# Long VectorE operations cut into pieces, later node rows, sixteen transfers in flight, and biases read from PSUM in a two-layer graph network

## What was changed

Six edits. The node rows are loaded by the ranking's loader, behind the edges, instead of in the setup block, which waited for them. Four long VectorE operations of the first block (the scans over the sorted columns, the one-hot of tiles, the subtraction and the product over the queries) are issued in pieces, and so is the one-hot diagonal of the attention. The two scatters and three gathers keep sixteen transfers in flight in four parts of four; the first gather's buffer grows from 8 to 16 tiles. The experts' output biases are added tile by tile, behind each chunk, from a copy in PSUM.

```diff
         @block.sync
         def _(sp):
-            sp.dma_start(c.X[:, 0:T - 1, :], ...).then_inc(load_sem, 16)
-            sp.wait_ge(zero_sem, 1)
-            sp.dma_start(c.X[0:LAST, T - 1, :], ...).then_inc(load_sem, 16)
-            sp.wait_ge(load_sem, 32)
...
+    def load(self, sp, rows=False):
         sp.dma_start(self.key[:], e.key).then_inc(self.key_in, 16)
         sp.dma_start(self.val[:], e.val).then_inc(self.loaded, 16)
         sp.dma_start(self.pay[:], e.payload).then_inc(self.loaded, 16)
+        if rows:
+            sp.dma_start(c.X[:, 0:T - 1, :], ...).then_inc(c.rows_loaded, 16)
+            sp.wait_ge(c.tail_zeroed, 1)
+            sp.dma_start(c.X[0:LAST, T - 1, :], ...).then_inc(c.rows_loaded, 16)
...
-            run = seen[:, s, :, :].rearrange("p t j -> p (t j)")
-            ch.then(dve.tensor_tensor_scan(run, gate[:].rearrange("p t j -> p (t j)"), run, 0.0, ALU.mult, ALU.add))
+            for lo in range(0, T, SCAN_PIECE):          # SCAN_PIECE = 3
+                hi = min(lo + SCAN_PIECE, T)
+                run = seen[:, s, lo:hi, :].rearrange("p t j -> p (t j)")
+                op = dve.tensor_tensor_scan(run, gate[:, lo:hi, :].rearrange("p t j -> p (t j)"), run, 0.0,
+                                            ALU.mult, ALU.add)
+            ch.then(op)
...
-        ch.then(dve.tensor_tensor(hot_tile[:], ... [P, J, T] ..., ALU.is_equal))
+        for lo in range(0, J, TILE_PIECE):              # TILE_PIECE = 16, J = 256
+            op = dve.tensor_tensor(hot_tile[:, lo:lo + TILE_PIECE, :], ..., ALU.is_equal)
...
-        dve.tensor_tensor(qh, qh, by_head(q_max), ALU.subtract).then_inc(q_shift, 1)
+        for lo, hi in spans:                            # two tiles of 25 each
+            op = dve.tensor_tensor(qh[:, lo:hi], qh[:, lo:hi], by_head(q_max, lo, hi), ALU.subtract)
+        op.then_inc(q_shift, 1)
...
-        dve.tensor_tensor(qh, qh, by_head(q_sum), ALU.mult).then_inc(q_ready, 1)
+        for lo, hi in spans:
+            op = dve.tensor_tensor(qh[:, lo:hi], qh[:, lo:hi], by_head(q_sum, lo, hi), ALU.mult)
+        op.then_inc(q_ready, 1)
...
-            h, turn = (j - begin) % RING // HALF, (j - begin) // RING        # RING = 8, HALF = 4
+            h, turn = (j - begin) % FLIGHT // HALF, (j - begin) // FLIGHT    # FLIGHT = 16
...
-    e.rows_in = c.sb(ctx, f"rows_{e.name}", [P, RING, width])
+    e.rows_in = c.sb(ctx, f"rows_{e.name}", [P, FLIGHT, width])
...
-            k = t % RING
-            if k % HALF == 0:
-                pool.wait_ge(used, t // HALF + 1)
+            k = t % FLIGHT
+            if t >= FLIGHT and k % HALF == 0:
+                pool.wait_ge(used, (t - FLIGHT) // HALF + 1)
...
-        dve.tensor_tensor(from_hot[:], ... [P, T, P] ..., ALU.mult).then_inc(diag_ready, 1)
+        for t in range(T):
+            op = dve.tensor_scalar(from_hot[:, t, :], c.ident[:], er.from_row[:, t:t + 1], None, ALU.mult)
+        op.then_inc(diag_ready, 1)
...
+        bias_room = lambda x: c.bank[:, 6, x % 2 * D:x % 2 * D + D]
+        biased = 0
         for k, (lo, hi) in enumerate(cuts):
             chunk(k, lo, hi)
-            if k in BIAS_BEHIND:                        # {2: 0, 5: 1, 8: 2}
-                x = BIAS_BEHIND[k]
+            if k == 0:
                 dve.wait_ge(b2_in, 16)
-                dve.wait_ge(y_done, (x + 1) * T)
-                ch.then(dve.tensor_tensor(y[:, x, :, :], y[:, x, :, :], b2[:, x:x + 1, :].to_broadcast([P, T, D]), ALU.add))
+            for at in range(biased, (EXP_BEHIND[k] + 1) * CHUNK_TILES):
+                x, t = at // T, at % T
+                dve.wait_ge(y_done, at + 1)
+                if t == 0:
+                    ch.then(dve.tensor_copy(bias_room(x), b2[:, x, :]))
+                dve.tensor_tensor(kept(x, t), kept(x, t), bias_room(x).rearrange("p (k d) -> p k d", k=KD), ALU.add)
+                biased = at + 1
...
-        dve.wait_ge(y_done, EXPERTS1 * T)
-        for k in range(KD):
-            half = c.xT[:, k, :].rearrange("p (t d) -> p t d", d=P)
-            ch.then(dve.tensor_tensor(half, half, b2[:, last_x:EXPERTS1, k * P:(k + 1) * P].to_broadcast([P, T, P]), ALU.add))
```

More of the change, by code:

```diff
@@ L37 @@
 HALF = RING // 2
+FLIGHT = 16
+PARTS_IN_FLIGHT = FLIGHT // HALF
 BODY_GROUPS = RING * P // GROUP
@@ L125, in stage_setup @@
     c.breaths = 0
-    load_sem = c.sem(ctx, "setup_loaded")
+    c.rows_loaded = c.sem(ctx, "node_rows_loaded")
     const_sem = c.sem(ctx, "constants_made")
-    zero_sem = c.sem(ctx, "tail_zeroed")
+    c.tail_zeroed = c.sem(ctx, "tail_zeroed")
     with ExitStack() as s, nc.Block() as block:
@@ L131, in stage_setup @@
         c.part_i = c.sb(s, "part_i", [P, 1], I32)
[L133 to L136, removed]
-            sp.wait_ge(zero_sem, 1)
-            sp.dma_start(c.X[0:LAST, T - 1, :], c.a["x"][(T - 1) * P:N, :]).then_inc(load_sem, 16)
-            sp.wait_ge(load_sem, 32)
         @block.vector
         def _(dve):
-            dve.memset(c.X[:, T - 1, :], 0.0).then_inc(zero_sem, 1)
+            dve.memset(c.X[:, T - 1, :], 0.0).then_inc(c.tail_zeroed, 1)
         @block.gpsimd
@@ L231, in __init__ @@
         self.past_summed = c.sem(ctx, f"past_summed_{e.name}")
-    def load(self, sp):
-        e = self.e
+    def load(self, sp, rows=False):
+        c, e = self.c, self.e
         sp.dma_start(self.key[:], e.key).then_inc(self.key_in, 16)
@@ L237, in load @@
         sp.dma_start(self.pay[:], e.payload).then_inc(self.loaded, 16)
+        if rows:
+            sp.dma_start(c.X[:, 0:T - 1, :], c.a["x"][0:(T - 1) * P, :].rearrange("(t p) d -> p t d", p=P))\
+              .then_inc(c.rows_loaded, 16)
+            sp.wait_ge(c.tail_zeroed, 1)
+            sp.dma_start(c.X[0:LAST, T - 1, :], c.a["x"][(T - 1) * P:N, :]).then_inc(c.rows_loaded, 16)
         sp.wait_ge(self.empty, 1)
@@ L372, in _ @@
     def _(sp):
-        r.load(sp)
+        r.load(sp, True)
         meet(sp, met, met_n)
@@ L615, in _ @@
         ch.then(dve.tensor_copy(tile[:], low_i[:]))
-        ch.then(dve.tensor_tensor(hot_tile[:], c.iota[:, 0:T].rearrange("p (o t) -> p o t", o=1).to_broadcast([P, J, T]),
-                                  tile[:].rearrange("p (j o) -> p j o", o=1).to_broadcast([P, J, T]), ALU.is_equal))
-        dve.sem_inc(consts, 1)
+        some = [P, TILE_PIECE, T]
+        for lo in range(0, J, TILE_PIECE):
+            op = dve.tensor_tensor(hot_tile[:, lo:lo + TILE_PIECE, :],
+                                   c.iota[:, 0:T].rearrange("p (o t) -> p o t", o=1).to_broadcast(some),
+                                   tile[:, lo:lo + TILE_PIECE].rearrange("p (j o) -> p j o", o=1).to_broadcast(some),
+                                   ALU.is_equal)
+        op.then_inc(consts, 1)
         ch.then(dve.memset(gate[:], 1.0))
@@ L695 @@
 KEY_BITS = 12
+TILE_PIECE = 16
+SCAN_PIECE = 3
 START_W = 5
@@ L771, in scatter_records @@
     turns = c.sem(ctx, f"scatter_turns_{e.name}_{begin}")
-    moved = [c.sem(ctx, f"records_moved_{e.name}_{begin}_{h}") for h in range(2)]
+    moved = [c.sem(ctx, f"records_moved_{e.name}_{begin}_{h}") for h in range(PARTS_IN_FLIGHT)]
     @block.gpsimd
@@ L788, in _ @@
             breathe(c, pool)
-        for h in range(2):
-            pool.wait_ge(moved[h], 16 * sum((j - begin) % RING // HALF == h for j in range(begin, end)))
+        for h in range(PARTS_IN_FLIGHT):
+            pool.wait_ge(moved[h], 16 * sum((j - begin) % FLIGHT // HALF == h for j in range(begin, end)))
 def norm_stage(c, block, ctx, name, met_n, first, rows=None):
@@ L824, in _ @@
         ch = Chain(dve, step)
+        if first:
+            dve.wait_ge(c.rows_loaded, 32)
         for t in range(T):
@@ L1057, in _ @@
         qh = q[:, 0:T, :].rearrange("p t (h d) -> p t h d", h=HEADS0)
-        qs = [P, T, HEADS0, DH0]
-        by_head = lambda b: b[:].rearrange("p (t h o) -> p t h o", h=HEADS0, o=1).to_broadcast(qs)
+        spans = [(lo, min(lo + 2, T)) for lo in range(0, T, 2)]
+        by_head = lambda b, lo, hi: b[:, lo * HEADS0:hi * HEADS0].rearrange("p (t h o) -> p t h o", h=HEADS0, o=1)\
+            .to_broadcast([P, hi - lo, HEADS0, DH0])
         ch.then(dve.tensor_reduce(q_max[:].rearrange("p (t h) -> p t h", h=HEADS0), qh, AX.X, ALU.max))
-        dve.tensor_tensor(qh, qh, by_head(q_max), ALU.subtract).then_inc(q_shift, 1)
+        for lo, hi in spans:
+            op = dve.tensor_tensor(qh[:, lo:hi], qh[:, lo:hi], by_head(q_max, lo, hi), ALU.subtract)
+        op.then_inc(q_shift, 1)
         dve.wait_ge(q_exp, 1)
@@ L1125, in gather_rows @@
 def gather_rows(c, block, ctx, e, table, width, used):
-    e.rows_in = c.sb(ctx, f"rows_{e.name}", [P, RING, width])
+    e.rows_in = c.sb(ctx, f"rows_{e.name}", [P, FLIGHT, width])
     turns = c.sem(ctx, f"gather_turns_{e.name}")
-    e.gathered = [c.sem(ctx, f"gathered_{e.name}_{k}") for k in range(RING)]
+    e.gathered = [c.sem(ctx, f"gathered_{e.name}_{k}") for k in range(FLIGHT)]
     @block.gpsimd
@@ L1178, in _ @@
     def _(pe):
```

(45 more changed lines are left out.)

## The program it belongs to

```python
xn = _layernorm(x)
x = x + L0_gnn(xn, edge_index, edge_weight)     # segment_sum((xn @ W)[dst] * weight, src) + bias
      + L0_mix(xn)                              # softmax(q) over features, softmax(k) over nodes, (k^T v) q
x = x + L0_ffn(_layernorm(x))                   # shared expert + 2 of 8 private experts per node
xn = _layernorm(x)
x = x + L1_gnn(xn, edge_index, edge_attr_2)     # edge softmax per target, 4 heads, messages of 64
      + L1_mix(xn)
x = x + L1_ffn(_layernorm(x), edge_index2)      # 4 experts; gates from an attention over the router edges
# L1_ffn: out += gate[e] * (gelu(x @ W1[e] + b1[e]) @ W2[e] + b2[e]) for 4 experts
```

## The kernel as it stood

| | us |
|---|---|
| median of 3 runs | 3142.43 (3142.36 to 3143.42) |
| the profiled execution, its own time | 3146.65 |
| its span in the trace | 3144.9 |
| GpSimd busy (POOL) | 2328.3 (74%) |
| TensorE busy (PE) | 2158.2 (69%) |
| VectorE busy (DVE) | 1702.6 (54%) |
| ScalarE busy (ACT) | 1049.6 (33%) |
| indirect issues of the two scatters (782) | 787.3 |
| of the messages' gather (440) | 472.1 |
| of the first gather (416) | 402.4 |
| of the router's gather (256) | 262.6 |

### Its profile

The page is one execution under the profiler, slowest core; times in us unless marked ns, Lnnn a source line. Parts: engine busy times, 40 slices in busy tenths (PEclk is TensorE's granted clock), DMA queues, the critical chain, the costliest instruction groups (busy, mean ns, idle before and its releaser), DMA issues. The chain is left out here.

```text
span 3144.9 us, 35840 instructions
## 1 busy us (share of the span) xinstructions
PE 2158.2 (69%) x9611; PEld 1600.2 (51%) x9611; DVE 1702.6 (54%) x4522; ACT 1049.6 (33%) x2865; POOL 2328.3 (74%) x4104
## 2 busy tenths in 40 slices
PE   0284471157766768999999976966666656999930
PEld 0163361034443437788888864544444435777720
DVE  7846888156678874101111153668888883232337
ACT  0121252055555532122222212225656541343310
POOL 2888888668888867877877654878888832888870
PEclk9986555588888877999999997977877876999965
DMA  1010000333333331356666423212222241111101
GB/s 60 17 44 2 6 3 2 137 116 104 105 103 104 102 76 40 121 176 198 191 198 194 142 82 81 57 43 51 48 51 49 50 20 39 20 33 29 20 13 42
DMA packets 173605, 233.51 MB, mean 74 GB/s; under 512 B 59898, under 2 KB 136828, under 8 KB 172412
## 3 DMA queue, kind: packets, MB, share of 16 engines
q0 software_dynamic: 73664, 103.00, 14.7%
q1 hardware_dynamic: 98332, 119.57, 12.1%
q10 hardware_dynamic: 1440, 9.06, 0.7%
HBM read 192.44 MB, written 39.04 MB: 74 GB/s over the span
## 5 line engine op out<-in xcount | busy, mean ns | idle before, releaser
L786 POOL DMA_INDIRECT slots_gnn<-rec_gnn,slot_row_gnn x782 | 787.3, 1007 | 260.9 <-issue 152.6
L2096 POOL DMA_INDIRECT arena<-table,slot_gnn x440 | 472.1, 1073 | 158.8 <-issue 82.6
L1142 POOL DMA_INDIRECT rows_gnn<-support,slot_gnn x416 | 402.4, 967 | 107.3 <-issue 59.8
L1187 PE MATMUL banks<-rows_gnn,one_hot 128*128 128x256 f32 x832 | 307.9, 478 | 232.1 <-DMA rows_gnn<-support,slot_gnn 230.3
L1187 PEld LDWEIGHTS banks<-rows_gnn,one_hot 128*128 128x128 f32 x832 | 154.9, 222 | 366.5 <-DMA rows_gnn<-support,slot_gnn 226.6
L2183 PE MATMUL banks<-weighted,one_hot 128*128 128x260 f32 x880 | 283.1, 479 | 60.7 <-ACT weighted L2158 59.9
L2543 POOL DMA_INDIRECT source_rows<-table_g,source_router x256 | 262.6, 1026 | 51.2 <-issue 41.8
L764 POOL MEMSET idle<- 128x1 bf16 x2044 | 255.5, 125 | 0.8
L2183 PEld LDWEIGHTS banks<-weighted,one_hot 128*128 128x128 f32 x880 | 194.6, 232 | 118.9 <-issue 85.8
L1670 ACT ACTIVATE hidden_private<-banks,b_private 128x256 f32<-128x256 f32 x256 | 121.4, 474 | 353.0 <-PE banks L1638 352.6
L1638 PE MATMUL banks<-slot_xT,w_private 128*128 128x256 f32 x1024 | 228.9, 382 | 1.0 <-DVE slot_xT L1683 1.0
(11 more groups left out here) (504 smaller groups left out, 3771.7 us busy)
## 6 DMA issues: line engine op xcount, KB each, us to landing
w_private<-in_w1p SPq DMA_DIRECT2D x32, 1024.0 KB
w_private<-in_w2p SPq DMA_DIRECT2D x32, 1024.0 KB
slots_gnn<-rec_gnn,slot_row_gnn POOLq DMA_INDIRECT x782
slot_x<-zero_rows ACTq DMA_DIRECT2D x8, 1024.0 KB, 20.7
slot_rows<-slot_x SPq DMA_DIRECT2D x32, 256.0 KB
slot_y<-slot_out SPq DMA_DIRECT2D x32, 256.0 KB, 2.2
arena<-table,slot_gnn POOLq DMA_INDIRECT x440
rows_gnn<-support,slot_gnn POOLq DMA_INDIRECT x416, 2.8
```

The lines of the kernel that those rows point to most:

```text
L786: pool.indirect_dma_start(e.slots, bass.IndirectOffsetOnAxis(e.rows[:, j:j + 1], 0), e.rec[:, j, :], None)\
L1142: pool.indirect_dma_start(e.rows_in[:, k, :], None, table, bass.IndirectOffsetOnAxis(row, 0))\
L1187: mm = pe.matmul(bank_of(k // per), hot[:, k, :], e.rows_in[:, k, :], start=k % per == 0, stop=k % per == per - 1)
L2096: pool.indirect_dma_start(c.raw[:, t % RAW_RING, :], None, c.table1, bass.IndirectOffsetOnAxis(row, 0))\
```

## Timing with the edit

New time over old: 0.9841, so faster.

The changed kernel takes 3094.2 us in the median, against 3142.65 us for the kernel before: a ratio of 0.9841 (95% interval 0.9831 to 0.9852), 48.4 us less. One execution of the changed kernel ran at a granted clock of 0.693 instead of 0.83 and took 3431.7 us; the ratio leaves it out. The profiled execution took 3090.4 us (span 3088.6), 3.8 us under its median, where that of before lay 4 us above its own; so the two traces differ by 56 us, and what follows divides those 56.

A forecast was written before the change was run, and what follows sets the result against it. GpSimd's issue of indirect transfers, stalled under long VectorE operations, was taken as the bound. First scatter 19, first gather 10 and attention 11 summed to 40 us, so 3102 us, eight times in ten between 3078 and 3122.

The forecast's parts named there:

- the four terms: First scatter: about 7 us from earlier loading and 12 from cut operations; first gather 10; attention 11.
- Loading the node rows behind the edges: First scatter: keys no longer wait behind the node rows, so ranking and the scatter come about 7 us forward.
- The first block's pieces: First scatter: cutting the one-hot of tiles, two query passes and four scans saves 12 us of GpSimd's stall.
- The total stall of 40 us: First scatter: 391 issues at 1.052 us in the mean against 0.95 undisturbed, about 40 us of stall.
- Eight more transfers in flight: First gather: GpSimd once stood 18.28 us behind TensorE; eight more transfers, about 1.27 us each, hide some 10 us.
- Waits of 28 us in the second scatter: Scatter under the private experts: set by TensorE and the arithmetic, so nothing is gained there.
- The attention, 11 us: Attention: the end moves only about 6 us as TensorE's experts take over, and 5 more at the last bias.
- The two transfers held by the last bias: End of the attention: 5 us gained where the last bias stalled the two transfers of 3.44 us and its neighbour.
- The strongest way to a slower kernel: Attention: late small bias additions delay ScalarE and stop TensorE's experts; some 15 us lost, 3155 us; slower given 0.03.
- Pieces and operands in PSUM let GpSimd in between.: Under long VectorE operations: cutting them and using operands in PSUM was taken to free GpSimd's indirect issues; no separate size.

The follow-up runs named there:

- the fourth run: The changed kernel with the biases read directly from SBUF in the tile by tile additions, without the copy in PSUM: 3108.1 us, ratio 0.9884.

## Afterwards

### Why the prediction was right, and where its terms were off

The main cause of the 48.4 us is that GpSimd's indirect issues are no longer held back by VectorE: an issue that began while VectorE ran a long operation on two operands in SBUF lasted until 0.8 us behind that operation's end (an issue of 6.54 us under an operation of 6.83 us, where an undisturbed one takes 0.95), and in the first scatter GpSimd's issues set the end. With the first block's operations whole again and all else as changed, seven issues of 3.1 to 6.6 us came back and the kernel took 3111.6 us against 3094.2: 17.4 us, the largest single part. Whole bias additions cost 7.4 us (3101.6), and eight transfers in flight instead of sixteen 8.0 us (3102.2). The earlier start of the first scatter, 58.3 to 50.8 us, is read from the two traces alone; no run undid it. These four make 40.2 us; the other 8 or so, the pieces of the attention's diagonal among them (2.5 us in the traces), were not taken apart.

- **Forecast: 3102 us, a gain of 40; measured 3094.2, a gain of 48.** The direction and the mechanism held; three of the four terms came out larger than forecast, the depth a little smaller.
- **Loading the node rows behind the edges, about 7 us.** The keys are asked for at 6.19 instead of 13.62 us, and the first scatter issue came 7.4 us sooner.
- **The first block's pieces, put at 12 us.** This is the term that was mis-sized: the stage from the first scatter issue to the first gather issue became 21.4 us shorter, and undoing the pieces alone cost 17.4. (Some 4 us less idle time between the scatter's issues came with the depth: with eight in flight they are back, though the gather then began only 1.1 us later.) The total stall of 40 us was read right, but the 12 was a guess about the share of the operations that are cut. The seven longest issues in the trace of before, one under each of the seven operations that are cut, come to 25.9 us where seven undisturbed ones take 6.7: 19.2 us, which could have been read ahead.
- **Eight more transfers in flight, some 10 us, in the first gather only.** The gather became 9.2 us shorter, and undoing the depth cost 8.0, of which the gather's part is 7.0 us in the trace. GpSimd got 24 transfers far and not 16 before its long wait for TensorE, and all its waits for TensorE there fell from 26.9 to 18.5 us. Waits of 28 us in the second scatter went away and gave nothing, as forecast: from the sending of the nodes to the fetch of the experts' rows it took 546 us with either depth, because TensorE's experts fill it (busy for 538 of them).
- **The attention, 11 us.** It became 15.6 us shorter. That TensorE would take over the end was right: its experts ended 23.2 us ahead of the last step before, and 17.0 after. The two transfers held by the last bias were put right at 5 us: the 25 issues of the node states span 29.9 us instead of 34.8. What this term missed, though the way to a slower kernel named it, is that the experts too depend on the attention's gather: ScalarE does the exponentials in between, so a late chunk stops TensorE. Their second layer's matmuls, first to last, took 349.0 us before and 344.3 after, and 355.8 with the bias additions read from SBUF, the longest gather among the runs with the change. TensorE stood behind ScalarE for 3.1 us before and for 9.8 in that run; the list of waits after the change has none.
- **The strongest way to a slower kernel, small bias additions that come late and stop the experts, at 3155 us.** It didn't come with the operand in PSUM. With the same additions read from SBUF it did, in part: 3108.1 us, still 35 under the kernel before.
- **"Pieces and operands in PSUM let GpSimd in between."** Half of it held throughout. Under the additions with the operand in PSUM GpSimd was never held, and the gather's 256 issues took 0.953 us in the mean. Pieces did it in the first block, where in every run with them no issue took over 1.73 us; in the attention most rows of pieces of 256 elements on two operands in SBUF held it as long as the whole row, up to 7.3 us. That the pieces worked in the first block is luck as far as the runs tell, since what decides it stayed open. The trace of before could have warned on one half: an operation of 3.62 us with an operand in PSUM and a reduction of 3.48 us left the issues at 0.96 us.

The Trainium skill, "SBUF — State Buffer", section "Who interferes with whom", says that a VectorE instruction with two SBUF inputs contends with a GpSimd instruction that reads SBUF, one with at most one such input and outside the two-port modes doesn't, and a reduction never does. The traces agree: 6.55 us under 6.83, against 0.96 under the operand in PSUM and the reduction. The same section tells of a probe in which tensor_tensor did not stall a DMA issued by GpSimd; here an addition of 6.79 us held an issue for 7.50 us, so for indirect issues the measurement decides. Of the two-port modes it says that whoever issues first gets the shared pair for the whole instruction; here, outside those modes, one issue was held through a row of up to twenty instructions.

### What to carry to other kernels

Where GpSimd's indirect issues set the pace, list its longest issues and the VectorE operation above each: those on two operands in SBUF are the ones to move, and the sum of the excess is the gain to expect as long as GpSimd ends that stage. Putting one operand in PSUM was the sure remedy here; cutting into pieces worked in one stage and not in another, so look at the issues under the pieces before trusting it. Deeper flights pay only where the issuing engine really stands, and every gain ends where the next engine takes over, here TensorE in the attention.

### What was not expected of the hardware

A row of short additions can hold an indirect issue longer than any one of them: twenty of 0.34 us, read from SBUF, held one for 7.30 us. Half the length, swapped operands, a pattern with a gap and a signal behind each were held all the same. Yet four rows of the same kind let GpSimd in (0.94 to 1.04 us an issue), in three of the four runs that read the biases from SBUF: the last expert's rows of five and ten in the run with one wait ahead of each row, and its last row of ten in two runs with a wait in front of each addition. In the fourth run that last row, with waits too, held an issue for 3.96 us; and in two of the three the rows just before, on the same buffer, had held issues for 2.28 to 3.97 us. So neither the waits nor the buffer decides alone. In the first block pieces of the same 256 elements never held an issue. What decides is open; that the first block scatters and the attention gathers can't be all of it, since those four rows let gathers in.
